# Mixer, dense layer and experts as one stage with a written order of steps for each engine

### Which function is being tuned?

```python
# x: rows after attention, normed once more; E = 192, 12 heads of 16, HID = 768, 4 experts, top 2
q, k, v = jnp.split(_ln(x, ln1_g, ln1_b) @ in_w.T + in_b, 3, axis=-1)
attn = jax.nn.softmax(jnp.einsum('bqhd,bkhd->bhqk', q, k) / sqrt(16), axis=-1)
x = x + jnp.einsum('bhqk,bkhd->bqhd', attn, v).reshape(B, N, E) @ out_w.T + out_b   # mixer
x = x + gelu(x @ mlp_w1 + mlp_b1) @ mlp_w2 + mlp_b2                                 # dense layer
xm = _ln(x, ln2_g, ln2_b)
topv, topi = jax.lax.top_k(xm @ gate_w.T + gate_b, 2)
comb = einsum('bnk,bnke->bne', softmax(topv), one_hot(topi, 4))
for e in range(4):                                                                  # experts
    moe_out += comb[..., e:e + 1] * (gelu(xm @ exp_w1[e] + exp_b1[e]) @ exp_w2[e] + exp_b2[e])
return x + moe_out        # and h is added outside
```

### What was edited?

`mixer` and `experts` become one function. The dense layer works on pairs of tiles (256 tokens) instead of units of four: DX transposes a pair's rows, D1 is the first layer with two hidden chunks to a PSUM bank, DE the GELU on ScalarE, DG the high half on GpSimd and the low half on VectorE, D2 the second layer into a ring bank, DF its two additions. Its steps, the mixer's and those of the first twelve expert chunks (L1, L2) stand in four written lists, one for each engine. Chunks from the twelfth on follow a generated order as before. Weights of experts 2 to 4 take the place of mixer buffers and are split once those are free. The rows of `h1` are loaded by unit, and SyncE issues the weight loads.

```diff
-def mixer(nc, keep, dram):
+def mixer_and_feed_forward(nc, keep, dram):
+        weights = [ffn_weights(sb, f) for f in range(2)]
...
+        with ExitStack() as former:
+            sf = into(former)
+            probs = sf("probs", [P, 2, STRIPS, SETS, P])
+            dgelu = sf("dgelu", [P, BLOCKS, 2 * PT])
+            dhid_hi, dhid_lo = (sf(n, [P, HC, PT], F32R) for n in ("dhid_hi", "dhid_lo"))
...
+        weights.append(ffn_weights(sb, 2))
+        weights.extend(ffn_weights(sb, f) for f in (3, 4))
+        ps_scores = ps("scores", [P, STRIPS, 512])
+        ps_out = ps_scores
...
+        ORDERS = {
+            "pe": """X:0.0 X:0.1 Q:0.0 Q:0.1 Q:0.2 V:0.0 S:0 S:1 V:0.1 V:0.2 V:0.3 S:2 X:1.0 X:1.1 S:3 T:0 Q:1.0 T:1 S:4 A:0 Q:1.1 S:5 T:2 O:0 S:6 T:3 Q:1.2 V:1.0 A:1 S:7
+                    O:1 T:4 T:5 DX:0 S:8 T:6 V:1.1 V:1.2 S:9 D1:0.0 A:2 D1:0.1 D1:0.2 T:7 V:1.3 O:2 S:10 A:3 X:2.0 T:8 S:11 O:3 D2:0.0 X:2.1 S:12 T:9 DX:1 D2:0.1 Q:2.0
...
+                    D1:7.2 L1:8 L2:5 L1:9 L1:10 D2:7.0 L2:6 L2:7 D2:7.1 L1:11 L2:8 L2:9""",
+            "act": """X:0.0 X:0.1 Q:0.0 Q:0.2 E:0 E:1 X:1.0 X:1.1 E:2 P:0 Q:1.0 P:1 E:3 E:4 P:2 E:5 P:3 Q:1.2 E:6 P:4 P:5 GW:0 DX:0 E:7 P:6 E:8 DE:0.0 DE:0.1 DE:0.2 P:7 E:9
+                    X:2.0 P:8 E:10 X:2.1 P:9 DX:1 E:11 Q:2.0 P:10 DE:1.0 DE:1.1 P:11 DE:1.2 E:12 E:13 Q:2.2 E:14 E:15 P:12 DX:2 P:13 P:14 DE:2.0 DE:2.1 DE:2.2 P:15 E:16
+                    X:3.0 E:17 X:3.1 E:18 P:16 Q:3.0 P:17 DX:3 E:19 P:18 E:20 DE:3.0 DE:3.1 P:19 DE:3.2 P:20 E:21 Q:3.2 E:22 DX:4 E:23 P:21 E:24 DE:4.0 P:22 DE:4.1 DE:4.2
+                    P:23 E:25 E:26 EX:0.0 E:27 EX:0.1 P:24 E:28 DX:5 P:25 E:29 P:26 DE:5.0 DE:5.1 DE:5.2 P:27 P:28 E:30 P:29 E:31 DX:6 P:30 EXP:0 DE:6.0 DE:6.1 DE:6.2
+                    P:31 L1:0 L1:1 L1:2 L1:3 DX:7 L1:4 L1:5 DE:7.0 L1:6 DE:7.1 L1:7 DE:7.2 L1:8 L1:9 L1:10 L1:11""",
...
+        first_steps = {engine: list(steps_of(engine)) for engine in ORDERS}
+        for i in range(FIRST, len(chunks)):
+            chunk(i)
...
+        def walk_order(engine, do):
+            for step, i in first_steps[engine]:
+                do[step](i)
             for step, i in order:
                 if step in do:
                     do[step](i)
...
             def weight_his(i):
                 if part == 0:
                     pool.wait_ge(stage_loaded, 64 * (f + 1))
+                    if f == 2:
+                        pool.wait_ge(v_ready, TILES)
+                        pool.wait_ge(exps_ready, HALVES)
+                    elif f > 2:
+                        pool.wait_ge(out_filled, TILES)
...
+            def dense_his(i):
+                nc.gpsimd.tensor_scalar(dhid_hi[:, 2 * k:2 * k + 2, :], dgelu[:, k, :]..., 1.0, 1.0, ALU.mult, ALU.mult).then_inc(d_hi, 1)
...
+            def dense1(i):
+                for c in range(2):
+                    cols, to = slice((2 * k + c) * P, (2 * k + c + 1) * P), slice(c * PT, (c + 1) * PT)
+                    for n, (w, x, part) in enumerate(passes):
+                        last = nc.tensor.matmul(ring[:, bank("D1", i), to], w[:, cols], x[:, part, :], start=n + c == 0, stop=n == 4 and c == 1)
...
+            def layer2(i):
+                pe.wait_ge(lo_ready, i + 1)
+                if i == 0:
+                    pe.wait_ge(exps_ready, HALVES)
...
+            def dense_gelu(i):
+                for c in range(2):
+                    part = slice(c * PT, (c + 1) * PT)
+                    last = nc.scalar.activation(dgelu[:, k, part], ring[:, bank("D1", i), part], ACT.Gelu, bias=b1[:, 2 * k + c:2 * k + c + 1])
...
-        mixer(nc, keep, dram)
-        experts(nc, keep, dram)
+        mixer_and_feed_forward(nc, keep, dram)
```

More of the change, by code:

```diff
@@ L792, in mixer @@
     PAIR = 2 * HD
-    SPLIT_STEPS = 6
+    HALVES = 2 * TILES
+    HALF = STRIPS // 2
+    UNIT_HALVES = 2 * UNIT
+    TWO = 2
+    PT = TWO * P
+    DENSES = TILES // TWO
+    BLOCKS = HC // 2
+    LAG = 2
+    XSETS = 2
     with ExitStack() as ctx:
-        sb = lambda name, shape, dt=F32: ctx.enter_context(nc.sbuf_tensor(f"mix_{name}", shape, dt))
+        into = lambda stack: lambda name, shape, dt=F32: stack.enter_context(nc.sbuf_tensor(f"mix_{name}", shape, dt))
+        sb = into(ctx)
         ps = lambda name, shape: ctx.enter_context(nc.psum_tensor(f"mix_{name}", shape, F32))
@@ L839, in mixer @@
[L839 to L877, removed]
@@ new lines, in mixer_and_feed_forward @@
+        b1 = sb("b1", [P, FFNS * HC])
+        b2 = sb("b2", [P, FFNS, D])
+        ln2 = sb("ln2", [P, 2, 2])
+        raw_gate = sb("raw_gate", [P, 2, NEXP])
+        g_hi, g_lo, g_half, g_stack = (sb(f"gate_{n}", [P, NEXP], F32R) for n in ("hi", "lo", "half", "stack"))
+        b_gate = sb("b_gate", [P, NEXP])
+        earlier = sb("earlier", [P, NEXP, NEXP])
+        h1 = sb("h1", [P, UNIT, D])
+        xt_full = sb("xt_full", [P, 2, UT])
+        hid_hi = sb("hid_hi", [P, 3, UT], F32R)
+        hid_lo = sb("hid_lo", [P, 3, UT], F32R)
@@ new lines, in mixer_and_feed_forward, with put @@
+        ring = ps("ring", [P, RING, 512])
+        ffns = [(u, f) for u in range(UNITS) for f in range(1, FFNS)]
+        chunks = [(u, f, c) for u, f in ffns for c in range(HC)]
+        NORM_PARTS = 2 + ROOT_PARTS + 1
+        FIRST = 2 * HC
+        after = {}
+        def put(i, *steps):
+            after.setdefault(i, []).extend(steps)
+        for u in range(1, UNITS):
+            i = (u - 1) * NEXP * HC + (NEXP - 1) * HC
+            if u > 1:
+                put(i, ("EN", (u, NORM_PARTS - 1)), ("B", u))
+            put(i + 1, ("EX", (u, 0)))
+            put(i + 2, ("EX", (u, 1)))
+            put(i + 3, ("EG", u))
+            put(i + 4, ("EB", u))
+            put(i + HC + 1, ("RANK", u))
+            put(i + HC + 3, ("EXP", u))
+            put(i + HC + 5, ("GATES", u), *(("WEIGH", (u, e)) for e in range(NEXP)))
+            if u + 1 < UNITS:
+                for part in range(NORM_PARTS - 1):
+                    put(i + 3 + part, ("EN", (u + 1, part)))
@@ new lines, in mixer_and_feed_forward, with second, chunk @@
+        for part in range(3):
+            put(FIRST + part, ("H", (4, part)))
+            put(FIRST + part + 1, ("W", (4, part)))
+        def second(i):
+            order.append(("L2", i))
+            if i % HC == HC - 1:
+                order.append(("EF", i // HC))
+        def chunk(i):
+            early = i % HC == LAG - 1 and i >= LAG
+            if early:
+                second(i - LAG)
+            order.append(("L1", i))
+            if i >= LAG and not early:
+                second(i - LAG)
+            order.extend(after.get(i, ()))
@@ new lines, in steps_of @@
+        def steps_of(engine):
+            for word in ORDERS[engine].split():
+                kind, _, place = word.partition(":")
+                numbers = tuple(int(n) for n in place.split("."))
+                yield kind, numbers if len(numbers) > 1 else numbers[0]
+        first_steps = {engine: list(steps_of(engine)) for engine in ORDERS}
+        order = []
+        for i in range(FIRST, len(chunks)):
+            chunk(i)
+        for i in range(len(chunks) - LAG, len(chunks)):
+            second(i)
@@ L881, in mixer @@
         slot_of, slots = {}, 0
-        for step, i in order:
-            for part in range({"X": 2, "Q": 1, "V": 1, "T": HALF, "A": 1, "O": 1}.get(step, 0)):
+        for step, i in first_steps["pe"] + order:
+            for part in range({"X": 1, "Q": 1, "V": 1, "T": HALF, "A": 1, "O": 1, "DX": 1, "D1": 1, "D2": 1, "EX": 1, "EG": 1, "EB": 1, "L1": 1}.get(step, 0)):
                 slot_of[step, i, part] = slots
@@ L905, in mixer @@
             if step == "X":
-                emptied[slot] = ((zt_ready, 2 * i + part + 1),)
+                emptied[slot] = ((zt_ready, 2 * i[0] + i[1] + 1),)
             elif step == "Q":
@@ L924, in mixer, with _, load_weights, load_h1 @@
         tile_of = lambda t: slice((t % UNIT) * P, (t % UNIT + 1) * P)
+        tiles_of = lambda u: slice(u * UNIT, (u + 1) * UNIT)
+        @block.sync
+        def _(sp):
+            def load_weights(f):
+                if f:
+                    sp.wait_ge(weights_lo, 3 * f)
+                for half_rows in range(2):
+                    sp.dma_start(stage[half_rows * TAIL:(half_rows + 1) * TAIL, 1, :], dram["w1"][f, MAIN:D, :]).then_inc(stage_loaded, 16)
+                sp.dma_start(stage[:, 0, :], dram["w1"][f, 0:MAIN, :]).then_inc(stage_loaded, 16)
+                sp.dma_start(stage2[:, :, :], dram["w2"][f].rearrange("(c p) n -> p c n", p=P)).then_inc(stage_loaded, 16)
+            def load_h1(u):
+                if u:
+                    sp.wait_ge(base_ready, u)
+                sp.dma_start(h1[:, :, :], dram["h1"][u * UT:(u + 1) * UT, :].rearrange("(b p) d -> p b d", p=P)).then_inc(h1_loaded, 16)
+            def store(u):
+                sp.wait_ge(expert_free, (ffns.index((u, FFNS - 1)) + 1) * UNIT)
```

(198 more changed lines are left out.)

492 lines of the change are left out of this document (167 added, 325 removed).

### Where does the old version spend its time?

The page is one execution under the profiler, slowest core; times in us unless marked ns, Lnnn a source line. Parts: engine busy times, 40 slices in busy tenths (PEclk is TensorE's granted clock), DMA queues, the critical chain, the costliest instruction groups (busy, mean ns, idle before and its releaser), DMA issues. The chain is left out here.

```text
span 904.2 us, 16184 instructions
## 1 busy us (share of the span) xinstructions
PE 804.1 (89%) x5880; PEld 721.8 (80%) x5880; DVE 532.7 (59%) x1404; ACT 477.0 (53%) x1282; POOL 267.3 (30%) x479
## 2 busy tenths in 40 slices
PE   0398999999999999986679897779899999999997
PEld 0298999999999999986558676668778898888987
DVE  4855454545555455345687777437877565665564
ACT  2255363635354444441575878555555665566654
POOL 6372020202020202021246779600207024061060
PEclk9999999999999999998786999899999999999999
DMA  8353333333332323331101111030000000000000
GB/s 241 99 107 71 78 73 71 80 70 80 71 80 70 80 70 79 72 80 45 48 1 62 63 62 41 23 93 1 1 1 1 1 18 1 19 1 1 18 1 18
DMA packets 33615, 47.30 MB, mean 52 GB/s; under 512 B 4672, under 2 KB 28608, under 8 KB 33536
## 3 DMA queue, kind: packets, MB, share of 16 engines
q1 hardware_dynamic: 28240, 34.63, 16.0%
q0 software_dynamic: 2544, 9.05, 3.4%
q10 hardware_dynamic: 2752, 2.59, 1.1%
HBM read 30.53 MB, written 15.73 MB: 51 GB/s over the span
## 5 line engine op out<-in xcount | busy, mean ns | idle before, releaser
L1524 DVE TENSOR_TENSOR ffn_hid_lo<-ffn_gelu,ffn_hid_hi 128x512 fp32r<-128x512 f32 x120 | 95.6, 799 | 105.4 <-ACT ffn_hid_hi L1498 104.2
L1452 PE MATMUL ffn_ps_out<-ffn_weights_w,ffn_hid_hi 128*128 128x384 f32 x480 | 144.1, 357 | 3.0 <-DVE ffn_hid_lo L1524 2.6
L1494 ACT ACTIVATE ffn_gelu<-ffn_ring,ffn_b 128x512 f32<-128x512 f32 x120 | 82.3, 686 | 110.8 <-PE ffn_ring L1441 107.1
L454 POOL TENSOR_SCALAR attn_probs<-attn_probs,attn_inverse 128x128 f32<-128x128 f32 x128 | 48.1, 376 | 288.4 <-DVE attn_inverse L744 280.6
L1453 PE MATMUL ffn_ps_out<-ffn_weights_w,ffn_hid_lo 128*128 128x192 f32 x480 | 120.6, 251 | 0.0
L1452 PEld LDWEIGHTS ffn_ps_out<-ffn_weights_w,ffn_hid_hi 128*128 128x128 f32 x480 | 90.0, 188 | 9.9 <-DVE ffn_hid_lo L1524 5.1
L1453 PEld LDWEIGHTS ffn_ps_out<-ffn_weights_w,ffn_hid_lo 128*128 128x128 f32 x480 | 91.3, 190 | 4.1
L937 POOL TENSOR_SCALAR mix_probs<-mix_probs,mix_inverse 128x128 f32<-128x128 f32 x192 | 73.9, 405 | 56.3 <-DVE mix_inverse L1188 56.3
L613 ACT ACTIVATE attn_probs<-ps_scores,attn_neg_max 128x128 f32<-128x128 f32 x128 | 45.4, 366 | 77.6 <-DVE attn_neg_max L740 77.6
L1498 ACT ACTIVATE ffn_hid_hi<-ffn_gelu 128x512 fp32r<-128x512 f32 x120 | 75.9, 632 | 3.8
L1382 POOL TENSOR_SCALAR ffn_bias_part<-ffn_b,ffn_gates 128x192 f32<-128x192 f32 x64 | 37.4, 602 | 134.9 <-DVE ffn_gates L1558 133.8
(11 more groups left out here) (272 smaller groups left out, 2182.8 us busy)
## 6 DMA issues: line engine op xcount, KB each, us to landing
v_rows<-attn_v_flat SPq DMA_DIRECT2D x16, 768.0 KB, 3.3
attn_v_rows<-v_rows SPq DMA_DIRECT2D x128, 96.0 KB, 3.7
mix_stage<-in_w POOLq DMA_DIRECT2D x5, 576.0 KB, 4.9
mix_stage<-in_w POOLq DMA_DIRECT2D x10, 192.0 KB, 3.3
mix_stage<-in_w POOLq DMA_DIRECT2D x5, 384.0 KB, 4.1
attn_stage_main<-in_w_qkv SPq DMA_DIRECT2D x2, 768.0 KB, 8.1
h_rows<-hin SPq DMA_DIRECT2D x8, 192.0 KB, 2.0
ffn_base<-h_rows SPq DMA_DIRECT2D x1, 1536.0 KB, 9.2
```

Source lines behind the costliest of these rows:

```text
L454: last = nc.gpsimd.tensor_scalar(probs[:, n, j, :], probs[:, n, j, :], inverse[:, n, j:j + 1], float(D) ** -0.5, ALU.mult, ALU.mult)
L1452: nc.tensor.matmul(ps_out[:, b, 0:2 * D], hid_hi[:, i % 3, tile], w2[:, c, :, :], start=c == 0, stop=False)
L1494: nc.scalar.activation(gelu[:, i % 2, :], ring[:, bank("L1", i), :], ACT.Gelu, bias=b1[:, f * HC + c:f * HC + c + 1]).then_inc(chunk_read, 1)
L1524: nc.vector.tensor_tensor(hid_lo[:, i % 3, :], gelu[:, i % 2, :], raw(hid_hi[:, i % 3, :]), ALU.subtract).then_inc(lo_ready, 1)
```

### How fast was the old version?

| what | value |
|---|---|
| time, median of 3 runs | 911.65 us (911.03 to 914.28) |
| profiled execution: its time / its span | 905.92 / 904.2 us |
| TensorE (PE) busy | 804.1 us, 89% |
| TensorE weight loads (PEld) | 721.8 us, 80% |
| VectorE (DVE) busy | 532.7 us, 59% |
| ScalarE (ACT) busy | 477.0 us, 53% |
| GpSimd (POOL) busy | 267.3 us, 30% |
| chain that ended last, largest line | PE L1441 (first layer of a chunk), 14% |

### What was predicted before the run?

No engine was full; the softmax chain caused the mixer's idle time. Merged, TensorE needs at least 107 + 60 + 3 = 170 us against 220; about 190 expected, 30 to 33 gained: 880 us, range 862 to 902.

### Faster or slower?

New time over old: 0.9605, so faster.

| what | before | after |
|---|---|---|
| time, median | 912.96 us (4 runs, 911.03 to 915.14) | 877.0 us (4 runs, 875.9 to 878.04) |
| ratio after / before | | 0.9605, 95% interval 0.9577 to 0.9633 |
| profiled execution: its time / its span | 905.92 / 904.2 us | 875.9 / 874.1 us |
| PE, DVE, ACT, POOL busy | 804.1, 532.7, 477.0, 267.3 us | 792.7, 534.2, 475.8, 275.1 us |

The kernel became 4% faster. The two profiled executions differ by 30.1 us in span; the medians differ by 36, because the profiled execution of before is 7 us quicker than its median. Busy times have hardly moved, so the gain isn't work that went away.

What follows compares the result with a forecast made beforehand.

Steps and rivals of the forecast that it cites:

- TensorE has 33 us of idle time and 19 us of lost clock in the mixer that dense matmuls can use: Mixer, 440 to 600 us: TensorE idle 33 us; at full clock its work would take about 107 us, another 19 us.
- The clock may hold up: Mixer, 440 to 600 us: dense matmuls filling the waits may hold up TensorE's clock, granted at 0.74, 0.94 and 0.87 before.
- GELU between exponentials costs some 13 table loads, 17 us of ScalarE, below TensorE's bound: Merged mixer and dense part: about 13 switches at 1.28 us bring ScalarE to 142 us, below TensorE's 170.
- Slower: the loads and GELUs stretch the softmax chain until too little work covers it, 918 us: Softmax chain: each dense pair adds 2.6 + 4 us, eight pairs over 50 us; kernel about 918 us; slower: chance 0.05.
- Four in-order queues in lock step don't reach their bound: Merged mixer and dense part: about 190 us expected where TensorE needs at least 170, so 30 to 33 us gained.
- the bound of 50: Merged mixer and dense part: TensorE needs at least 170 us against 220 before, so the gain is at most 50 us.
- The weights of the last three experts may give back a microsecond or two: Expert stage: these weights, now split while experts run, may cost a microsecond or two of the gain.
- The dropped handover: Between mixer and dense layer, inside 560 to 600 us: the change drops the handover, where 11 us were idle.

### Why the prediction came close, and which of its steps failed

The kernel takes 877.0 us, 0.9605 of before (0.9577 to 0.9633). **The main cause is the overlay: the dense layer's matmuls fill the time in which TensorE stood idle or at a lower clock in the mixer.** With six of the eight dense pairs put behind the mixer again, and function, pairs, loads and dropped handover kept, the kernel took 923.9 us (ratio 1.0151). TensorE was then idle for 34.7 of the 160 us from 440 to 600 us, against 33.4 before the change and 13.1 with it. Some of the 5.5% between the two runs is a slightly poorer dense stretch, so the overlay is worth a little less than that.

- *TensorE has 33 us of idle time and 19 us of lost clock in the mixer that dense matmuls can use.* Right as a ceiling. From 500 to 620 us it is idle for 1.0 us at clock 1.00; from 420 us to the end 19 us of idle and 11 of busy time went, in the two profiled executions.
- *The clock may hold up.* Right where the matmuls run without a pause, 1.00 from 500 to 600 us against 0.94 and 0.87 before. After the one wait of 7.5 us it fell to 0.66 for 480 to 500 us; with that wait taken away 440 to 500 us ran at 1.00. The Trainium skill, "TensorE: Matmul & The Clock Gate", section "Part 1: The HAM clock gate (the "warmup" mystery)", has two clocks, 1.2 and 2.4 GHz, chosen by how busy the engine has lately been. The trace agrees: TensorE waits 10.1 us up to 435 us, the granted clock from 430 to 440 us is 0.50, the 1.2 GHz level, and a 512-column matmul then takes 0.63 us; five microseconds later, at a granted clock of 0.96 from 440 to 450 us, one takes 0.39 us.
- *GELU between exponentials costs some 13 table loads, 17 us of ScalarE, below TensorE's bound.* Right in count (13), size (1,283 ns) and in being off the path: with Identity in place of GELU, and its values left out, 12 of them vanish and the ratio is 0.9600. The Trainium skill, "ScalarE: Activation LUTs", section "What ACT_TABLE_LOAD costs", gives the same 1,283 ns and 1,380 ns of drain besides, 2.66 us a switch. Here the 13 loads have 0.2 us of idle time in front of them, and one of them runs 475.50 to 476.78 with GELU from 476.79, so no such drain is seen. The GELUs took 19.6 us where 16.5 were expected, on an engine with room for it.
- *Slower: the loads and GELUs stretch the softmax chain until too little work covers it, 918 us.* It didn't happen: TensorE's wait for normalised probabilities fell from 22.5 to 9.2 us, and without 12 of the 13 switches the kernel is no faster (0.9600 against 0.9605).
- *Four in-order queues in lock step don't reach their bound: the merged part takes about 190 us where TensorE's work is 170, so 30 to 33 us are gained of 50.* The gain is 36 us by the medians and 30 by the profiled executions, so the size was near, but the cause given is the step that failed, and that the number came close is in part luck. From 500 to 620 us, where no step waits for a DMA, the same four queues leave TensorE idle for 1.0 us. Most of the loss is two places in the written lists where a step that waits for a DMA stands in front of ready work: residual rows at the head of VectorE's list (6.1 us, TensorE idle 10.1, against 2.0 there before the change) and the second network's weights in GpSimd's (11.0 us, TensorE idle 7.5 and then at the lower clock). Moved behind, the second gives 1.0% (ratio 0.9509), and both 1.4%, 13 us (0.9465). With both moved the gain is 49 us, about the bound of 50 in size; some 5 us of it are idle time saved behind 620 us, for which the bound doesn't account.
- *The weights of the last three experts may give back a microsecond or two.* TensorE is idle for 2.3 us from 640 to 660 us, and no run tells how much of it they cause; from 620 to 700 us it is idle for 2.7 us, against 6.1 before the change, so nothing was given back there on the whole, although GpSimd stands 15.8 us at a weight load there. The weight load that cost most was another, the second network's, which the prediction passed over although it stood in the lists.
- *The dropped handover.* 11.1 us idle from 560 to 600 became 1.0. Dense work covers that stretch too. With the handover still dropped but six dense pairs behind the mixer, 6.4 us were idle there and the kernel was no faster than before; what the handover alone is worth stays open.

### What carries over to other kernels?

Where no engine is full and the time goes in a chain between engines, lay independent work over it: idle time and lost clock are the ceiling, each engine's sum with its table switches the check. In a written order look for every step that waits for a DMA and ask what ready work stands behind it in the same queue. In an experiment, a removed part should be put back in an order that is itself sound, or the experiment measures the order.

### What did the runs show of the hardware?

- In this kernel a pause of 7.5 us in TensorE came with a lower clock after it: 480 to 500 us had 14.0 us busy at a granted clock of 0.66, where the kernel without the pause had 19.2 at 1.00. The whole kernel differed by 9 us.
- GpSimd copies 128x512 to the high half for the dense layer in 618 ns at the median, but in 768 ns on average and 1,744 at most over the 24 copies. What slows the long ones was not tried.
- Two changes of order that each shorten a wait of TensorE were worth different amounts. One cut 10.1 us at the start to 4.0 and gave 0.1% alone, within the noise, and about 0.4% on top of the other; the other took away the 7.5 us and gave 1.0%. Why the first gave so little alone is open.
